# Marking the values equal to a threshold with one replacement over the row instead of sixteen over segments

## What was changed

In the second step, `mark_ties` no longer works on the candidates. It fills eight values for each row, `tau` for the first `n_tau` of them and -1 for the others, from a constant 0, 1, ..., 7, and gives them to one replacement over the whole row of 3328. A row that keeps more than eight equal values raises the flag of the exact search. The tile that held the marked candidates is gone, and `w_left`, used after the steps, takes `q_st[0]` in its place.

```diff
-        cand_tie = sb("cand_tie", [P, 8 * SEGMENTS[1]])
-        cand_rank, cand_val = cand_left, cand
-        w_left = (cand_left, cand_tie)
+        tie_left = sb("tie_left", [P, 8])
+        tie_val = sb("tie_val", [P, 8])
+        counting = sb("counting", [P, 8])[:, :]
+        w_left = (cand_left, q_st[0])
...
+            for i in range(8):
+                V.memset(counting[:, i:i + 1], float(i))
...
                 if step == 0:
                     V.scalar_tensor_tensor(out=flag[:, 0:1], in0=n_tau[:, 1:2], scalar=n_tau[:, 0:1],
                                            in1=flag[:, 0:1], op0=ALU.subtract, op1=ALU.add)
-                    dve.drain()
+                else:
+                    V.scalar_tensor_tensor(out=flag[:, 0:1], in0=n_tau[:, 0:1], scalar=8.0,
+                                           in1=flag[:, 0:1], op0=ALU.is_gt, op1=ALU.add)
+                dve.drain()
...
             def mark_ties(par):
-                segments = SEGMENTS[1]
-                width, n_cand = NP // segments, 8 * segments
-                V.tensor_scalar(cand_tie[:, 0:n_cand], cand[:, 0:n_cand], tau[:, :], None, ALU.is_equal)
-                V.tensor_scalar(cand_val[:, 0:n_cand], cand[:, 0:n_cand], tau[:, :], tau[:, :], ALU.is_equal, ALU.mult)
-                dve.drain()
-                V.tensor_tensor_scan(cand_rank[:, 0:n_cand], cand_tie[:, 0:n_cand], cand_tie[:, 0:n_cand], 0.0,
-                                     ALU.add, ALU.max)
-                dve.drain()
-                V.scalar_tensor_tensor(out=cand_val[:, 0:n_cand], in0=cand_rank[:, 0:n_cand], scalar=n_tau[:, 0:1],
-                                       in1=cand_val[:, 0:n_cand], op0=ALU.is_le, op1=ALU.mult)
-                dve.drain()
-                for s in range(segments):
-                    part = slice(s * width, (s + 1) * width)
-                    V.match_replace(out=a_buf[:, part], in_to_replace=cand_val[:, 8 * s:8 * s + 8],
-                                    in_values=e_buf[par][:, part], imm_value=4.0)
+                V.tensor_scalar(tie_left[:, :], counting, n_tau[:, 0:1], 1.0, ALU.is_lt, ALU.subtract)
+                V.tensor_scalar(tie_val[:, :], counting, n_tau[:, 0:1], tau[:, :], ALU.is_lt, ALU.mult)
+                dve.drain()
+                V.tensor_tensor(tie_val[:, :], tie_val[:, :], tie_left[:, :], ALU.add)
+                dve.drain()
+                V.match_replace(out=a_buf[:, :], in_to_replace=tie_val[:, :], in_values=e_buf[par][:, :],
+                                imm_value=4.0)
                 dve.drain()
```

## What the kernel has to compute

```python
def _adj_from_feats(Xa, W1, W2, W3):
    logits = (Xa @ W1) @ W2 @ (Xa @ W3).T / TAU
    idx = jnp.argsort(-logits, axis=1)
    vals = jnp.take_along_axis(logits, idx, axis=1)
    csum = jnp.cumsum(jax.nn.softmax(vals, axis=1), axis=1)
    k_i = jnp.sum(csum < P_NUC, axis=1) + 1
    keep = ...                       # the k_i first of the sorted row
    return jax.nn.softmax(jnp.where(keep, logits, -jnp.inf), axis=1)

for s in range(2):
    A = _adj_from_feats(Xa, W1, W2, W3)
    Xf, Xb, Xa = Rf @ Xf, Rb @ Xb, A @ Xa
    Z = Z + (Xf @ U1[s] + Xb @ U2[s] + Xa @ U3[s])
```

## The kernel as it stood

| | |
|---|---|
| time, median of 3 runs | 2904.17 us |
| the profiled execution's own time | 2910.52 us |
| span of the profile | 2908.7 us |
| TensorE matmul busy (share of the span) | 2717.8 us (93%) |
| VectorE busy | 2195.6 us (75%) |
| ScalarE busy | 1731.4 us (60%) |
| chain that ended last, by engine | VectorE 36% and its queue 16%, TensorE 32%, issue 12% |
| second step: the 26 row maxima's `shifts` (L1261) | first start 953.6 us, last 2123.6 us |
| second step: instructions of the exact search | none in the trace |

### Its profile

How to read it: one execution, slowest core, us unless ns; L and a number is a source line. 1 busy time by engine, 2 the same in 40 slices (tenths; PEclk the granted TensorE clock), 3 DMA queues, 4 the chain that set the end, 5 groups by cost and what they waited for, 6 DMA issues and landing times.

```text
span 2908.7 us, 41204 instructions
## 1 busy us (share of the span) xinstructions
PE 2717.8 (93%) x11912; PEld 2006.5 (69%) x11912; DVE 2195.6 (75%) x5114; ACT 1731.4 (60%) x3180; POOL 125.5 (4%) x170
## 2 busy tenths in 40 slices
PE   4599999999999489999999999999998999999998
PEld 3377777777777256656566666666666888888886
DVE  4477777777777588889888988888984387776673
ACT  2678878878874767777777777687753411111110
POOL 0000000000000001100001010101011000000000
PEclk9799999999999699999999999999999999999999
DMA  1021111121121101111101011111111022222220
GB/s 51 30 72 50 61 62 49 56 67 49 52 69 40 60 26 39 41 39 41 52 28 53 29 51 38 41 38 41 38 42 64 24 76 77 78 98 76 76 78 29
DMA packets 40464, 151.17 MB, mean 52 GB/s; under 512 B 5921, under 2 KB 19680, under 8 KB 40032
## 3 DMA queue, kind: packets, MB, share of 16 engines
q1 hardware_dynamic: 40288, 149.53, 14.8%
HBM read 142.70 MB, written 3.41 MB: 50 GB/s over the span
## 4 chain that ended last, share of the span: by engine, by line
DVE 36%; PE 32%; DVEq 16%; issue 12%; ACT 2%; ACTq 1%; DMA 1%; POOLq 0%; POOL 0%; SPq 0%
PE bank_l L649 10%; PE bank_t L644 10%; DVE cand L1024 6%; DVE tops L1259 6%; DVE a_buf L1015 6%; DVEq L971 5%; DVE a_buf L1091 4%; PE bank_s L516 4%; PE bank_xa L470 3%; DVEq L1226 2%; DVEq L1213 2%; DVE ranked L1031 1%; DVE col_part L1234 1%; DVEq L1236 1%; DVEq L1035 1%
## 5 line engine op out<-in xcount | busy, mean ns | idle before, releaser
L516 PE MATMUL bank_s<-fb,ring 128*128 128x512 f32 x1352 | 619.9, 594 | 0.0
L516 PEld LDWEIGHTS bank_s<-fb,ring 128*128 128x128 f32 x1352 | 252.5, 190 | 244.5 <-issue 234.9
L470 PE MATMUL bank_xa<-xs,tr 128*128 128x256 f32 x1352 | 325.7, 382 | 10.5 <-ACT tr L662 10.5
L516 PE MATMUL bank_s<-xs,ring 128*128 128x257 f32 x1352 | 326.0, 379 | 0.0
L470 PE MATMUL bank_xa<-xa,tr 128*128 128x256 f32 x1352 | 321.1, 379 | 0.0
L470 PEld LDWEIGHTS bank_xa<-xa,tr 128*128 128x128 f32 x1352 | 251.8, 189 | 86.7 <-issue 55.2
L644 PE MATMUL bank_t<-fb,e 128*128 128x258 f32 x1352 | 299.0, 380 | 1.3 <-ACT fb L662 1.3
L649 PE MATMUL bank_l<-xa,kq 128*128 128x257 f32 x1352 | 297.9, 379 | 2.1 <-DVE kq L1362 2.1
L470 PEld LDWEIGHTS bank_xa<-xs,tr 128*128 128x128 f32 x1352 | 247.6, 189 | 60.8 <-ACT tr L662 29.7
L900 ACT ACTIVATE a_buf<-a_buf 128x3328 f32<-128x3328 f32 x26 | 77.4, 2977 | 356.3 <-DVE a_buf L1355 356.3
L649 PEld LDWEIGHTS bank_l<-xa,kq 128*128 128x128 f32 x1352 | 255.9, 189 | 40.1 <-DVE kq L1362 2.5
(11 more groups left out here) (216 smaller groups left out, 4005.6 us busy)
## 6 DMA issues: line engine op xcount, KB each, us to landing
ring<-in_adj_t SPq DMA_DIRECT2D x104, 832.0 KB, 4.6
e<-in_adj_t SPq DMA_DIRECT2D x52, 832.0 KB, 5.7
fb<-in_x SPq DMA_DIRECT2D x1, 3328.0 KB, 11.4
q_st<-kq SPq DMA_DIRECT2D x104, 32.0 KB, 3.2
kq<-in_x SPq DMA_DIRECT2D x26, 128.0 KB, 4.3
out<-stage SPq DMA_DIRECT2D x25, 128.0 KB, 1.7
kq<-in_u_all SPq DMA_DIRECT2D x1, 1536.0 KB, 6.4
ring<-in_rows SPq DMA_DIRECT2D x1, 384.0 KB, 3.5
```

Source lines behind the costliest of these rows:

```text
L470: last = mm(o, tr[par][:, b * P:(b + 1) * P], other, start=start, stop=stop)
L516: last = mm(bank_s[:, 0:width], ring[:, half, b * P:(b + 1) * P], src[:, j * row:j * row + width], start=(j == 0), stop=(j == NT - 1))
```

## Forecast, written ahead of the run

TensorE's 46 us a tile was taken as the floor, with VectorE nearly level. Gains of 20 to 30 us over 25 intervals and some 4 us at each end made 32 us off 2904: 2872 us, between 2854 and 2892.

## Timing with the edit

Change in run time: +257.3%.

The changed kernel takes 10387.41 us, the median of 4 runs (10380.15 to 10393.49), against 2902.2 us before (4 runs). The ratio is 3.573, 95% interval 3.562 to 3.585. The profiled execution took 10392.61 us, with a span of 10390.8 us.

What follows compares the result with a forecast made beforehand.

Steps and rivals of the forecast that it cites:

- strongest rival: Second step: a row with over eight kept ties sends its tile through exact search, 3080 us or more; slower result 0.10.
- a slower result: Whole kernel: slower by over 0.5%, chance 0.10; faster by over 0.5% had 0.80, within 0.5% 0.10.
- the sum: Whole kernel: 32 us off 2904, from 20 to 30 us over 25 intervals and some 4 us at each end.
- The price of the search: Flagged tile of the second step: 42 full-row passes of about 3.7 us with small operations between, at least 200 us.
- One replacement over 3328 elements: Marking of ties, second step: extrapolated to 3.6 us at about 1.03 ns an element.
- VectorE gives up 4 us a tile: Second step: 8.4 us a tile removed from VectorE, about 4.4 us added; 104 us in all.
- The sixteen pairs of value load and replacement: Old marking in the second step: removing them saves 16 x (0.359 + 0.081) = 7.0 us a tile.
- a floor of about 46 us: TensorE, second step: 182 instructions a tile take at least about 46 us, so most of VectorE's saving becomes idle time.
- The net gain: Whole kernel: 32 us off 2904 us.
- the 4 us at each end: First and last tile of the second step: some 4 us gained each, as no other tile's products cover the replacement.

## Afterwards

### Why the prediction was wrong

The prediction said 2872 us (2854 to 2892), and the kernel takes 10387 us. The main cause is the new limit on equal values and not the new replacement: a tile in which any of 128 rows keeps more than eight values equal to its threshold is flagged, and the flag sends it through an exact search of 301 us. This happens in 25 of the 26 tiles of the second step, and 25 x 301 = 7525 us, less some 25 us that the new marking saves, is close to the 7485 us of the loss (10387 against 2902 us). With that comparison alone added to the old kernel, the time was 10453 us; with it alone taken out of the changed kernel, which then keeps at most eight of a row's equal values, 2887 us. With the comparison at 16 and at 24, 19 and 4 tiles were searched (8594 and 4081 us).

**The step that failed is the frequency of the flag.** The prediction named this very path, a row with more than eight kept equal values that sends its tile to the exact search, as its strongest rival and then said that the profile before "tells nothing of how many ties a row keeps". That was true, and it should have moved the chances. Instead a slower result got 10%, and the sum put the search at nothing, as if no row ever had a ninth tie. The runs showed 25 searched tiles, 7500 us. Three things spoke against the sum beforehand. The second step alone had a marking of ties, made for up to eight in each of 16 segments. Nodes that keep the same single node in the first step leave it with equal features, by the formula, so equal values would come in groups in the second; how many of the ties come from this was not measured. And the flag is raised for a tile by the worst of its 128 rows: if one row in a hundred had more than eight ties, most tiles would have such a row. The absence of any search before the change was no comfort, because the old kernel sent a row there when its candidates could not settle it (when the eighth value of a segment or the last ranked value was not below the threshold, say), and not for the ninth tie of the row.

**The price of the search** was given as at least 200 us a tile, "which would give 3080 us or more". The 42 full-row passes are indeed 42 x 5.04 = 211 us, but 69 us of new candidates and 21 us of dropping ties follow, 301 us in all. The larger miss is the count: 3080 us is the time with one flagged tile, and "or more" was all that stood for many. With the measured 301 us and all 26 tiles the search would have made some 10,700 us.

**What the prediction said of the replacement itself** can be read from the changed kernel without the limit: 2887 against 2912 us on the same chip, ratio 0.9914 (0.9881 to 0.9947).

- One replacement over 3328 elements was extrapolated to 3.6 us from two shorter ones; it took 3.609 us. Against the 359 ns at 208 elements that is (3609 - 359) / 3120 = 1.042 ns an element. This is the slope that the Trainium skill states for built-in operations of one or two sources in "Vector Engine (DVE) Microarchitecture Reference", section "Measured stream behaviour on trn2" (1.0417 ns a column, one element per lane and cycle), and the trace agrees for this one.
- That VectorE gives up 4 us a tile was wrong. The sixteen pairs of value load and replacement were put at 16 x 0.44 = 7.0 us, the sum of their records; but the records overlap, a pair comes every 0.35 us, and the sixteen take 5.6 us in the old kernel's own trace. The whole marking fell from 7.2 (in every second tile 7.5) to 4.5 us: 2.7 to 3.0 us a tile. VectorE's busy time over the kernel fell by 69 us (2195.6 to 2126.9), and not by 104. It was luck that this miss did not show in the net gain, since TensorE set the limit either way.
- TensorE's work of a tile was taken as a floor of about 46 us that would swallow most of what VectorE gives up. That held. Without the limit the tiles come every 45.9 us (46.8 before), and from 1100 to 2100 us TensorE is busy 1000.00 of 1000 us, while VectorE waits 43.6 us for ScalarE's logit copies, 2.0 us a tile, where it waited 3.9 us in all before. So 25 us came off where VectorE was spared 2.7 to 3.0 us in each of 26 tiles, 70 us or more.
- The net gain was put at 32 us, within the 15 to 35 us of the interval and somewhat above its middle. Measured, the 25 intervals give 0.9 x 25 = 22 us, so nearly all of it; of the 4 us at each end that the prediction added on top, at most 3 are left in the 25 us.

**The clock of TensorE** fell in the searched stretch, and it is a result and not a cause. TensorE stood still for 293.21 us of a tile, and the granted clock was 0.51 between 1371 and 1666 us, the level of 1.2 GHz; the first five instructions of the logits after it took 2.26 us where five of them took 1.24 in the old kernel. The Trainium skill has the same two levels in "TensorE: Matmul & The Clock Gate", section "What's actually happening", and the trace agrees. Over the whole kernel TensorE's busy time rose by 55 us (2717.8 to 2772.5), about 2 us a searched tile against 301 us of search.

### What to carry to other kernels

When a change narrows the case that a fast path covers, its time is the fast path's time plus the share of flagged work times the price of the slow path, and that share comes from the data and not from the profile of a kernel that covered more. Count it before pricing anything else; and where a flag is raised per tile, count tiles with at least one bad row and not rows. If the count can't be had, give the slow result a chance that says so, and a time for many flagged tiles beside the one for a single tile.

The other half is about two nearly level engines: saving nearly 3 us a tile on one of them gives back only the distance to the other, here 0.9 us. And a loop of short instructions is priced from the distance between their starts, not from the sum of their records. Room for 32 ties by four full-row replacements (3139 us) costs more than the sixteen short ones (2914 us on the same chip), because VectorE then sets the pace.

### What the runs showed of the hardware that was not expected

An engine can stand still where its loop starts over, and this is part of its load. In the second step VectorE's program is written out for the first three tiles and the last three, and runs as a loop of two tiles, ten times over, in between. In the old kernel's trace VectorE stands still for 2.8 to 3.1 us ahead of a tile's first instruction, with nothing that the profile shows to wait for, 9 times: exactly where the loop starts over. The written-out tiles, the first tile of the loop and the second one of each pair have no such gap, although each goes through the same test of the flag. With the gap a tile takes 49 us or more, and its neighbour about 46. Without counting the gap, and with the saving of the marking put 1 us too high, the step with room for 32 equal values was forecast at 53 us a tile and came at 55.3. What makes the gap was not tried.

The profile's records of VectorE can overlap. A value load and a replacement over 208 elements have records of 0.08 and 0.36 us, but a pair comes every 0.35 us.
